# A Householder step moved behind the mixture in the units with experts

## The chip, the cores and the metric

The kernel runs on one core of a Trainium2 chip. The metric is the device time of one execution in microseconds (us). Before the change the median of three runs is 656.6 us (656.21 to 658.63).

## What is computed

The input x has shape (4, 256, 144), the condition (4, 144). Four layers follow one another, each conditioned by vectors made from silu(cond):

```python
x = _L0_cond_ref(x, cond, ...)   # attention with 16 heads of 9, then an MLP 144 -> 576 -> 144
x = _L1_cond_ref(x, cond, ...)   # the same attention, then 4 experts with top-2 gates
x = _L2_cond_ref(x, cond, ...)   # attention with normalised q and k, then an MLP
x = _L3_cond_ref(x, cond, ...)   # x + ((x U) R - x U) U^T
```

In the last layer U comes from a QR decomposition of P (144 x 64), and R is the matrix exponential of a skew matrix made from the condition. U depends on the weights alone, so it can be computed beside the other layers. The experts' layer ends with

```python
cw  = jnp.sum(jax.nn.one_hot(topk_idx, NUM_EXPERTS) * gates[..., None], axis=1)
moe = jnp.einsum('te,etc->tc', cw, eo)
return x + g_mlp[:, None, :] * moe
```

## The kernel before

The work is cut into 12 units, u = 0 to 11: unit u is the attention of layer u // 4 for batch row u % 4 (256 tokens in two tiles of 128). While a unit's attention runs (weights, exp, values, in eight groups g = 0 to 7 of two heads each), the same loop also makes the scores of unit u + 1, the MLP of unit u - 1, and the input, queries and keys of units u + 2 and u + 3. Each engine has its program written out by hand in the same order of units, groups and inner steps i = 0, 1, 2, and engines meet only at semaphores. Matmul results go through rings of PSUM tiles, D (3 slots) and A (2 slots): PE may fill a slot only when its reader has released it, in a fixed order of names.

The MLP done in units 5 to 8 is that of layer 1, with four experts; `several(u)` is true there. In these units PE runs fc1 of expert e in group e + 1 and fc2 of it in group e + 2. DVE's `mixture(u - 1, e)` (lines 1493 to 1515) follows the fc2 of its expert, at i = 1 of groups 2 to 5: two operations that read D and accumulate into `acc` (L1502 or L1504), and for the last expert the product with the gate (L1511) and the sum into x (L1515), which read SBUF alone. Behind it stands a `maxima` of the next unit's scores (L1241), at i = 2. `scores_at` places the pairs of heads: in units 5 to 8 groups 4, 5 and 6 have one pair each, at i = 2, and group 7 none.

The QR decomposition runs as 64 Householder steps, one a group from the second on (all groups but the first in units 1 to 8). Step j is, on DVE in `rotation` (lines 1432 to 1451): `update_rows(j - 1)` (L1306), which waits for POOL's weight of step j - 1 and applies it to Pt; one or two shuffles that spread row j (L1443; two up to j = 31); and two products with sums (L1446, L1449). POOL's `rotation` (lines 812 to 829) then computes the step's scalars in eight operations of 64 x 1, L820 to L829, the last of which gives the weight. In DVE's loop the step stands at i = 0, behind the maxima, the odd maxima and `normalise` of i = 0 and ahead of the mixture.

What else stands around it:

- DVE, end of group 5: `divide(u, 0)` (L1272 to L1281), then `norm_1(u + 3)` (moments, L1160 to L1167). Group 6, i = 0: `normalise` (L1175, L1178). Start of group 7: `cut_input` (L1125 to L1128), then `odd_maxima` (L1251, L1253).
- POOL, in each group: first the step's scalars, then, in group 4 of units 6 to 9, `third_parts(u + 2)` (L783, two operations), in group 6 of the units whose own layer has one expert `gated_mlp(u)` (L806, L809), and at the end of group 5 of the units with experts the rstd for `norm_1` (L774).
- SP: `store_parts(u + 2)` waits for the third parts (L624), `stack_parts(u + 2)` loads them in 24 transfers (L544), then up to nine skew rows (L672, in units 1 to 7), then `load_maxima(u + 1)` (L644), which puts the next unit's row of maxima into QS. PE's first `weights` of the next unit (L1801) wait for that load.
- PE: fc1 (L1989, L1994), fc2 (L2012), scores (L1775), values (L1815), transposes of the normalised input (L1699, L1703), the row of maxima (L1788), the projection (L2025). `keep_clock` (L1659) issues idle matmuls at places set by hand. Small jobs of the matrix exponential ("tay", DVE L1346, PE L1905) begin in unit 8.

Of the kernel before, what the change touches and what calls it, by code (L numbers as in the profile page):

```python
# [5 lines left out]
def cond_sequence_kernel(nc, t, out):  # L6
# [33 lines left out]
    NL, NU = 3, 12  # L40
# [44 lines left out]
    ODD_AT = {4: (0, 4), 7: (4, 8)}  # L85
    GATED_AT = 2, 6
    SPREAD_AT = 3
    VALUES_AT = {2: 0, 4: 1, 6: 2}
    DIVIDE_AT = {5: 0}
    OG, OW = 2, 16  # L90
# [7 lines left out]
    def spread_jobs(u):  # L98
        return [("rs", u, 0), ("rs", u, 1)] if u // B == 2 else []
# [7 lines left out]
    def mlp_end(u):  # L107

        return 1 + EXPERTS[(u - 1) // B] if u >= 1 else 0
# [10 lines left out]
    def several(u):  # L120
        return mlp_end(u) > 3
# [28 lines left out]
    def rotation_jobs(u, g):  # L150


        steps = [("qr", QR_AT[u, g])] if (u, g) in QR_AT else []
        if u == 0:
            return V_JOBS[2 * g:2 * g + 1] + steps, V_JOBS[2 * g + 1:2 * g + 2]
        if u < 2 * B:
            return steps, []
        at = 8 * (u - 2 * B) + g
        basis = T_JOBS[at - T_FROM:at - T_FROM + 1] if at >= T_FROM else []
        if at >= len(EXP_JOBS):  # L160
            at -= len(EXP_JOBS)
            return [], U_JOBS[at] if at < len(U_JOBS) else []
        return steps, [EXP_JOBS[at]] + basis

    def on_array(jobs):
        return [name for name in jobs if name[0] != "qr"]
# [9 lines left out]
    for u in range(NU + 1):  # L176
        for g in range(H // 2):
# [8 lines left out]
            for i in range(3):  # L186
# [4 lines left out]
                if i == 0 and u < NU:  # L191
                    d_order += on_array(rotation_jobs(u, g)[0])
            if g == SPREAD_AT and u + 2 < NU:
                d_order += spread_jobs(u + 2)
# [45 lines left out]
    with ctx:  # L240
# [461 lines left out]
        def _(pool):  # L702
# [74 lines left out]
            def third_parts(u):  # L777

                L = u // B
                for j, (a, b) in enumerate(QKJ[L]):  # L780
                    pool.wait_ge(p2_done, 2 * u + j + 1)
                    remainder(pool, u, j)
                    nc.gpsimd.tensor_tensor(parts[0:CH[L], 2, a:b, :], r1[0:CH[L], a:b, :],  # L783
                                            parts[0:CH[L], 1, a:b, :], ALU.subtract).then_inc(p3_done, 1)
# [73 lines left out]
            for u in range(NU + 1):  # L858
                if u >= 1:
                    deviation(LN_ORDER.index((2, u - 1)))  # L860
                for g in range(H // 2):
                    if u < NU:
                        for name in rotation_jobs(u, g)[0]:
                            rotation(name)
                    if g == 0 and u + 2 < 2 * B or g == SPREAD_AT + 1 and 2 * B <= u + 2 < NU:
                        third_parts(u + 2)
# [12 lines left out]
        def _(act):  # L879
# [60 lines left out]
            def first_parts(u):  # L940

                L, c = u // B, CH[u // B]
                act.wait_ge(parts_out[(u - 1) % 2], 16 * 3 * ((u - 1) // 2 + 1))
                for j, (lo, hi) in enumerate(QKJ[L]):
                    used(act, ("rs", u, j))
                    nc.scalar.copy(parts[0:c, 0, lo:hi, :], qn[:, lo:hi, :]).then_inc(p1_done, 1)
# [10 lines left out]
            def second_casts(u):  # L957

                c = CH[u // B]
                for j, (lo, hi) in enumerate(QKJ[u // B]):  # L960
                    remainder(act, u, j)
                    nc.scalar.copy(parts[0:c, 1, lo:hi, :], r1[0:c, lo:hi, :]).then_inc(p2_done, 1)  # L962
# [8 lines left out]
            def hidden(u, k):  # L971

                L = u // B
                group = hidden_chunks(L)[k]
                name = ("g", u, k)
                e0, c0, rows = group[0]
                n = len(group)
                at = experts_before(u) + e0
                written(act, name)
                if at == 0 and k == 0:  # L980
                    act.wait_ge(v_out, 16 * 4)
                if at >= 2 and c0 == 0:
                    written(act, fc2_job(at - 2))
                release(nc.scalar.activation(G[0:rows, at % 2, c0:c0 + n, :], A(name)[0:rows, 0:n, :],  # L984
                                             ACT.Gelu_apprx_tanh), name)
# [34 lines left out]
            for u in range(NU + 1):  # L1020
                for g in range(H // 2):
# [18 lines left out]
                    for i in range(3):  # L1040
# [4 lines left out]
                        if i >= 1 and u >= 1:  # L1045
                            for e in mlp_at(u - 1, g)[0]:
                                hidden(u - 1, 2 * e + i - 1)
                    if g == SPREAD_AT and 2 * B <= u + 2 < NU:
                        first_parts(u + 2)
                    if g == SPREAD_AT + 1 and 2 * B <= u + 2 < NU:  # L1050
                        second_casts(u + 2)
# [13 lines left out]
        def _(dve):  # L1065
# [116 lines left out]
            def ln_no(kind, u):  # L1182
                return LN_ORDER.index((kind, u))
# [367 lines left out]
            for u in range(NU + 1):  # L1551
                if u >= 1:
                    used(dve, ("proj", u - 1))
                    moments((u - 1) % B)
                    if u == NU:
                        rotate_input(1)
                    normalise(ln_no(2, u - 1), (u - 1) % B)
                if u > B and mlp_input_at(u) == (0, 0):
                    cut_mlp_input(u - 1)
                if 2 * B <= u + 2 < NU:  # L1560
                    variances(u + 2)
                if u > B and mlp_input_at(u) == (0, 1):
                    cut_mlp_input(u - 1)
                for g in range(H // 2):
                    if g == 2 and u >= 1 and (u - 1) // B != 1:
                        if u == NU:
                            rotate(1)
                        cut_mlp_input(u - 1)
                        if u == NU:
                            rotate_input(2)  # L1570
                            rotate(2)
                    if g == H // 2 - 1 and u + 3 < NU:
                        cut_input(u + 3)
                    for i in range(3):
                        if u + 1 < NU:
                            for h in scores_at(u, g, i)[::2]:
                                maxima(u + 1, h)
                            if i == 0 and g in ODD_AT:
                                odd_maxima(u + 1, *ODD_AT[g])
                        if g == 1 and i == 0 and u >= 1 and (u - 1) // B == 1:  # L1580
                            mlp_gates(u - 1)
                        if g == 2 and i == 1 and 2 * B <= u + 2 < NU:
                            inverse_deviations(u + 2)
                        if i == 0 and u + 3 < NU and g == norm_at(u)[1]:
                            normalise(ln_no(1, u + 3), (u + 3) % B)
                        if i == 0 and u < NU:
                            for name in rotation_jobs(u, g)[0]:
                                if name in V_JOBS:
                                    skew_vectors(name)
                                else:  # L1590
                                    rotation(name)
                        if i == 1 and u >= 1:
                            for e in mlp_at(u - 1, g)[1]:
                                mixture(u - 1, e)
                    if g == SPREAD_AT and 2 * B <= u + 2 < NU:
                        second_parts(u + 2)
                    if (u, g) in CUT_AT:
                        cut_weights(CUT_AT[u, g])
                    if g == 2 and u == B:
                        dve.wait_ge(qkv_in[2], 16)  # L1600
                        centre(Wqkv[:, 2, 0:2 * C], gm)
                    if g in DIVIDE_AT and u < NU:
                        divide(u, DIVIDE_AT[g])
                    if u < NU:
                        for name in rotation_jobs(u, g)[1]:
                            if name in V_JOBS:
                                skew_vectors(name)
                            else:
                                rotation(name)
                    if u + 3 < NU and g == norm_at(u)[0]:  # L1610
                        norm_1(u + 3)
                if u == NU - 1:
                    rotate_input(0)
                if u < NU:
                    divide(u, OG - 1)
                if u == NU - 1:
                    rotate(0)
                if u < NU and several(u):
                    residual(u)
                if u + 3 < 2 * B:  # L1620
                    second_parts(u + 3)
                if u < NU and not several(u):
                    residual(u)
# [5 lines left out]
        def _(pe):  # L1629
# [413 lines left out]
            for u in range(NU + 1):  # L2043
                idle = idle_at(u)
                for g in range(H // 2):
# [10 lines left out]
                    for i in range(3):  # L2056
# [9 lines left out]
                        if i == 0 and u < NU:  # L2066
                            for name in on_array(rotation_jobs(u, g)[0]):
                                rotation(name)
                    if g == SPREAD_AT and 2 * B <= u + 2 < NU:
                        deviations(u + 2)  # L2070
# [5 lines left out]
                    if u == NU and g == 2:  # L2076
                        rotate(2)
                    if g in VALUES_AT and u < NU:
                        values(u, VALUES_AT[g])
                    if u < NU:  # L2080
# [62 lines left out]
```

## Time and profile before

| | us |
|---|---|
| median of 3 runs | 656.6 |
| lowest, highest | 656.21, 658.63 |
| profiled execution | 661.1 |
| its span, first to last instruction | 659.4 |
| busy in the span: PE | 503.1 (76%) |
| DVE | 451.2 (68%) |
| ACT | 314.5 (48%) |
| POOL | 276.8 (42%) |

Durations in the rows below are those of the profiled execution. Units with experts take 48.0 to 63.0 us each: unit 5 runs from about 297 to 345 us of the span, unit 6 to 405, unit 7 to 466 and unit 8 to 529.

### The profile page before, as it was taken

What the parts mean: (1) busy time and instruction counts of PE and PEld (TensorE: products, weight loads), DVE (VectorE), ACT (ScalarE), POOL (GpSimd) and SP (SyncE); (2) the same over time, 40 slices, a digit from 0 to 9 for tenths busy, and PEclk for the clock granted to TensorE, in tenths of its full rate; (3) what the DMA queues carried; (4) which work ended last, traced back from release to release, by engine and by line L of the source; (5) the groups of instructions that cost most, each with busy time, mean ns of one, the idle gap of its engine ahead of it and who ended that gap; (6) DMA issues with size and microseconds to landing.
All of it is one profiled execution on the core that took longest, in us unless ns stands there. A gap on an engine that the chain in (4) does not pass through costs nothing.

```text
span 659.4 us, 12080 instructions
## 1 busy us (share of the span) xinstructions
PE 503.1 (76%) x3990; PEld 330.9 (50%) x3990; DVE 451.2 (68%) x1410; ACT 314.5 (48%) x451; POOL 276.8 (42%) x659
## 2 busy tenths in 40 slices
PE   2535677867867868699878957996997688888887
PEld 0301324545444545466646645673675455655554
DVE  7465588888878877776576684667678667557452
ACT  1212523723634526437738743782586284253521
POOL 6310156666656666644443362345245434110200
PEclk9755867978868888888979977895899699699998
DMA  7530621720201202002000020002001101100000
GB/s 194 163 86 2 195 68 24 227 57 12 82 14 29 56 1 58 27 1 82 0 2 1 1 70 13 1 2 82 1 2 45 38 1 29 56 1 1 2 10 27
DMA packets 47519, 29.11 MB, mean 44 GB/s; under 512 B 6036, under 2 KB 45534, under 8 KB 47332
## 3 DMA queue, kind: packets, MB, share of 16 engines
q1 hardware_dynamic: 46486, 27.90, 15.0%
q8 instruction: 32, 0.52, 0.3%
q10 hardware_dynamic: 972, 0.44, 0.2%
q14 instruction: 29, 0.24, 0.1%
HBM read 22.28 MB, written 5.94 MB: 43 GB/s over the span
## 4 chain that ended last, share of the span: by engine, by line
DVE 31%; PE 31%; POOL 16%; issue 12%; SPq 4%; DMA 3%; ACT 2%; ACTq 1%; POOLq 0%; DVEq 0%
PE A L1989 7%; PE D L2012 5%; DVE Pt L1306 3%; DVE vb L1443 3%; DVE nm L1241 3%; DVE xh L1175 3%; PE O L1815 3%; POOL qsc L822 3%; DVE sc L1251 2%; POOL qsc L827 2%; PE D L1775 2%; POOL rstd L774 2%; PE D L1659 2%; POOL qsc L828 2%; POOL qsc L826 2%
## 5 line engine op out<-in xcount | busy, mean ns | idle before, releaser
L1030 ACT ACTIVATE PT<-A 128x1024 f32<-128x1024 f32 x96 | 98.1, 1022 | 68.8 <-PE A L1801 68.1
L954 ACT CAST sc<-D 128x512 bf16<-128x512 f32 x96 | 56.0, 583 | 95.5 <-PE D L1775 95.4
L1659 PE MATMUL D<-ident 128*128 128x128 f32 x512 | 83.8, 321 | 19.4 <-DVE nm L1241 19.1
L1659 PEld LDWEIGHTS D<-ident 128*128 128x128 f32 x512 | 74.1, 226 | 32.7 <-DVE nm L1241 23.3
L820 POOL TENSOR_SCALAR qsc<-vb 64x1 f32<-64x1 f32 x64 | 19.3, 301 | 160.0 <-DVE vb L1443 160.0
L1989 PE MATMUL A<-h2T,W 128*128 128x256 f32 (+1 forms) x240 | 81.4, 432 | 1.5 <-ACT G L984 1.4
L1241 DVE TENSOR_REDUCE nm<-D 128x2 bf16<-128x512 f32 x96 | 66.3, 691 | 19.3 <-PE D L1775 18.4
L1775 PE MATMUL D<-KS,QS 54*128 54x256 bf16 x384 | 42.3, 301 | 45.3 <-DVE nm L1241 38.3
L1815 PE MATMUL O<-PT,V 128*32 128x256 f32 x768 | 62.7, 448 | 1.0 <-ACT PT L1030 0.5
L1306 DVE SCALAR_TENSOR_TENSOR Pt<-vb,qsc,Pt 64x143 f32<-64x143 f32 (+31 forms) x64 | 32.9, 514 | 27.2 <-POOL qsc L829 27.0
L774 POOL TENSOR_TENSOR rstd<-ve,mhalf 128x2 f32<-128x2 f32 x24 | 16.9, 706 | 79.1 <-DVE ve L1167 79.1
L1989 PEld LDWEIGHTS A<-h2T,W 128*128 128x128 f32 (+1 forms) x240 | 38.1, 200 | 20.7 <-issue 13.1
L1775 PEld LDWEIGHTS D<-KS,QS 54*128 54x128 bf16 x384 | 13.7, 97 | 64.9 <-issue 35.2
L1801 PE MATMUL A<-QS,KS 55*128 55x256 bf16 x384 | 41.4, 297 | 4.9 <-DMA QS<-nmT 4.3
L2012 PE MATMUL D<-W,G 128*128 128x144 f32 (+1 forms) x320 | 44.3, 287 | 0.0
L783 POOL TENSOR_TENSOR parts<-r,parts 96x512 bf16<-96x512 f32 (+2 forms) x24 | 23.5, 996 | 47.9 <-ACT parts L962 47.9
L2012 PEld LDWEIGHTS D<-W,G 128*128 128x128 f32 (+1 forms) x320 | 40.9, 190 | 3.7 <-issue 0.8
L984 ACT ACTIVATE G<-A 128x1024 f32<-128x1024 f32 (+1 forms) x48 | 33.5, 702 | 17.8 <-PE A L1994 17.0
L822 POOL TENSOR_TENSOR qsc<-qsc,phalf 64x1 f32<-64x1 f32 x64 | 38.8, 606 | 5.6 <-POOL qsc L820 0.4
L827 POOL TENSOR_TENSOR qsc<-qsc,mone 64x1 f32<-64x1 f32 x64 | 37.1, 580 | 5.3
L1994 PE MATMUL A<-h2S,W1S 99*128 99x256 bf16 (+1 forms) x120 | 35.1, 292 | 3.0 <-DVE h2S L1128 3.0
L1815 PEld LDWEIGHTS O<-PT,V 128*32 128x32 f32 x768 | 25.2, 122 | 21.8 <-issue 14.4
(279 smaller groups left out, 1023.7 us busy)
## 6 DMA issues: line engine op xcount, KB each, us to landing
parts_scratch<-parts SPq DMA_DIRECT2D x36, 144.0 KB
QS<-parts_scratch SPq DMA_DIRECT2D x144, 36.0 KB
KS<-parts_scratch SPq DMA_DIRECT2D x132, 36.0 KB
W<-in_L_cond_w_dram SPq DMA_DIRECT2D x10, 288.0 KB
gates<-gates_scratch SPq DMA_DIRECT2D x3, 576.0 KB, 5.4
W<-in_L_cond_W_dram SPq DMA_DIRECT2D x1, 1134.0 KB
WF<-in_L_cond_w_dram SPq DMA_DIRECT2D x5, 216.0 KB
x<-in_x_dram SPq DMA_DIRECT2D x4, 144.0 KB, 3.9
```

Source lines behind the costliest of these rows:

```text
L822: link(nc.gpsimd.tensor_tensor(norm, qsc[:, 0:1], phalf[0:DR, :], ALU.pow))
L827: link(nc.gpsimd.tensor_tensor(g, g, mone[:, :], ALU.pow))
L954: release(nc.scalar.copy(sc[:, h // 2, :, :], D(name)[:, :].rearrange("p (n k) -> p n k", n=NT)), name)
L1030: release(nc.scalar.activation(PT[:, n % NPT, :, :], A(name)[:, :, :], ACT.Exp, scale=SCALE), name)
L1241: release(nc.vector.tensor_reduce(nm[u % 2][:, :, h // 2], D(name)[:, :].rearrange("p (n k) -> p n k", n=NT), AX.X, ALU.max, negate=True), ...
L1306: nc.vector.scalar_tensor_tensor(Pt[:, j + 1:C], vb[:, j + 1:C], w, Pt[:, j + 1:C], ALU.mult, ALU.add).then_inc(qr_done, 1)
L1659: mm(into, ident[:, :], ident[:, :], start=True, stop=True)
L1775: last = mm(d[e][:, k * T:(k + 1) * T], QS[i][rows, h // 2, k * P:(k + 1) * P], KS[i][rows, h // 2, :], start=True, stop=True)
L1801: last = mm(a[:, 2 * e + k, :], KS[i][rows, g, k * P:(k + 1) * P], QS[i][rows, g, :], start=True, stop=True)
L1815: last = mm(O[32 * j:32 * j + 32, :], V[u % 3][:, k, 4 * q + j, :], PT[:, (2 * n + j // 2) % NPT, 2 * (j % 2) + k, :], start=e == 0 and k ...
L1989: mm(o, W1[L][:, e, c * P:c * P + rows], h2T[:, :], start=True, stop=False)
L2012: last = mm(o, G[0:rows, at % 2, c, k * P:(k + 1) * P], w2[0:rows, c, :], start=c == 0, stop=c == FC)
```

## The change

In the units for which `several(u)` is true, DVE issues the Householder step at i = 2, behind the maxima and the mixture, in the groups from index 4 on (the fifth to the eighth). Elsewhere it stays at i = 0. The programs of the other engines are the same.

```diff
     SPREAD_AT = 3
+    STEP_LAST_FROM = 4
     VALUES_AT = {2: 0, 4: 1, 6: 2}
...
                         if i == 0 and u + 3 < NU and g == norm_at(u)[1]:
                             normalise(ln_no(1, u + 3), (u + 3) % B)
-                        if i == 0 and u < NU:
+                        if i == (2 if several(u) and g >= STEP_LAST_FROM else 0) and u < NU:
                             for name in rotation_jobs(u, g)[0]:
                                 if name in V_JOBS:
                                     skew_vectors(name)
                                 else:
                                     rotation(name)
                         if i == 1 and u >= 1:
                             for e in mlp_at(u - 1, g)[1]:
                                 mixture(u - 1, e)
```

## Rows read from the trace of the kernel before

**Rows 1.** The page: the chain that ended last, shares by engine.
```profile
DVE 31%; PE 31%; POOL 16%; issue 12%; SPq 4%; DMA 3%; ACT 2%; ACTq 1%; POOLq 0%; DVEq 0%
```
**Rows 2.** Timeline, DVE, unit 5: start us, us, instruction [idle before, releaser].
```profile
327.39 0.64 DVE L1504 SCALAR_TENSOR_TENSOR acc<-D,cw,acc 128x144 f32<-128x144 f32 x2 [2.52 <-PE D L2012]
...
329.54 0.44 DVE L1272 STREAM_TRANSPOSE ob<-O 128x256 f32<-128x256 f32 x1
...
333.88 0.31 DVE L1306 SCALAR_TENSOR_TENSOR Pt<-vb,qsc,Pt 64x106 f32<-64x106 f32 x1
...
334.99 0.69 DVE L1241 TENSOR_REDUCE nm<-D 128x2 bf16<-128x512 f32 x1
```
**Rows 3.** Timeline, POOL, unit 6.
```profile
377.01 0.29 POOL L820 TENSOR_SCALAR qsc<-vb 64x1 f32<-64x1 f32 x1 [7.52 <-DVE vb L1443]
...
380.34 2.27 POOL L783 TENSOR_TENSOR parts<-r,parts 72x512 bf16<-72x512 f32 x2
383.19 0.28 POOL L820 TENSOR_SCALAR qsc<-vb 64x1 f32<-64x1 f32 x1 [0.58 <-DVE vb L1443]
...
386.98 0.33 POOL L829 TENSOR_SCALAR qsc<-qsc,below 64x1 f32<-64x1 f32 x1
388.44 0.70 POOL L774 TENSOR_TENSOR rstd<-ve,mhalf 128x2 f32<-128x2 f32 x1 [1.12 <-DVE ve L1167]
```
**Rows 4.** Timeline, SP queue, unit 6.
```profile
396.58 5.40 SPq L672 DMA_DIRECT2D Up<-skew_scratch  x9
402.08 1.33 SPq L644 DMA_DIRECT2D QS<-nmT  x2
```
**Rows 5.** Timeline, PE, unit 6.
```profile
379.87 2.72 PE L2012 MATMUL D<-W,G 128*128 128x144 f32 x20
...
404.59 0.61 PE L1801 MATMUL A<-QS,KS 55*128 55x256 bf16 x4 [3.43 <-DMA QS<-nmT]
```
**Rows 6.** Timeline, PE, end of unit 7.
```profile
465.77 0.39 PE L1801 MATMUL A<-QS,KS 55*128 55x256 bf16 x4 [0.83 <-DMA QS<-nmT]
```
**Rows 7.** Timeline, DVE, unit 6.
```profile
376.23 0.31 DVE L1306 SCALAR_TENSOR_TENSOR Pt<-vb,qsc,Pt 64x101 f32<-64x101 f32 x1
...
378.32 0.70 DVE L1241 TENSOR_REDUCE nm<-D 128x2 bf16<-128x512 f32 x1
380.41 2.32 DVE L1306 SCALAR_TENSOR_TENSOR Pt<-vb,qsc,Pt 64x100 f32<-64x100 f32 x1 [1.39 <-POOL qsc L829]
...
383.51 0.63 DVE L1504 SCALAR_TENSOR_TENSOR acc<-D,cw,acc 128x144 f32<-128x144 f32 x2
...
385.64 0.44 DVE L1272 STREAM_TRANSPOSE ob<-O 128x256 f32<-128x256 f32 x1
```
**Rows 8.** Timeline, POOL, unit 5.
```profile
332.33 0.70 POOL L774 TENSOR_TENSOR rstd<-ve,mhalf 128x2 f32<-128x2 f32 x1 [4.49 <-DVE ve L1167]
```
**Rows 9.** Timeline, DVE, unit 8.
```profile
501.34 0.29 DVE L1346 SCALAR_TENSOR_TENSOR E<-D,id 128x128 f32<-128x128 f32 x1 [1.02 <-PE D L1905]
...
515.14 2.16 DVE L1125 CAST cut<-hF 96x256 bf16<-96x256 f32 x1 [1.98 <-ACT hF L893]
```
**Rows 10.** Timeline, POOL, unit 8.
```profile
501.43 2.27 POOL L783 TENSOR_TENSOR parts<-r,parts 72x512 bf16<-72x512 f32 x2
...
516.67 0.48 POOL L809 TENSOR_TENSOR W2g<-W,gates 65x144 f32<-65x144 f32 x1
```
**Rows 11.** Tile acc: one line's instructions, ns min/median/max, first and last start.
```profile
L1511 DVE TENSOR_TENSOR acc<-acc,gates x4: 459/459/459, 328.1 to 505.2; 128x288 f32<-128x288 f32 x4
```
**Rows 12.** Timeline, PE, unit 8.
```profile
513.02 0.60 PE L1699 MATMUL D<-ident,xh 128*128 128x128 f32 x2 [3.74 <-DVE nm L1241]
```
**Rows 13.** Windows over the tails of units 5, 7, 8: busy us, then PEclk.
```profile
339.70:344.00 4.30, 4.10 (x37) 1.00 0.01 2
...
458.30:463.90 5.60, 5.57 (x37) 0.67 0.05 11
520.70:527.50 6.80, 6.78 (x38) 0.55 0.01 1
```

## The prediction

> **What bounds the kernel now.** I read the page first, then the chain of waits through units 5 to 8, then the timelines of DVE, POOL, SyncE's queue (SP) and PE over the end of each of these units. On the page no engine holds the span: the chain that ended last is 31% DVE, 31% PE, 16% POOL [rows 1]. So a step of DVE costs its length only where DVE is the last to arrive, and the question is where that is. In a unit with experts there are two stretches. Up to the last fc2 PE sets the pace: DVE stands idle 2.52 us before the mixture of the last expert, until PE releases it [rows 2]. After that mixture nothing of PE is left in the way, and the chain runs along DVE: mixture, the gate's product, the sum into x, a maxima, divide, moments, the rstd on POOL, normalise, transposes, cut, the odd maxima, then the values, the projection and the residual. The reader is to see that a Householder step ahead of the last mixture lies in PE's shadow, and that one behind it does not.
>
> In unit 6 a second chain is decisive. POOL makes the third parts of unit 8's queries and keys behind the scalar work of the step of group 4; when it is done the SP queue stores the parts, loads 24 stacks, then nine skew rows, and only then the row of maxima for the next unit [rows 3, 4]. PE waits 3.43 us for exactly this load before the first weights of unit 7 [rows 5]. In unit 7 the same wait is 0.83 us [rows 6].
>
> **Which steps really move.** The diff names groups 4 to 7 of units 5 to 8, sixteen steps. In group 7 nothing stands between i = 0 and i = 2 (no maxima, no mixture), so four of them stay. Twelve move: in group 4 behind the third mixture and a maxima, in group 5 behind the fourth mixture (with gate product and x sum) and a maxima, in group 6 behind a maxima alone. Nothing is added or removed: the same DVE instructions, the same eight POOL ones per step, no DMA and no matmul. A step occupies DVE from 333.88 to 334.99, 1.1 us [rows 2]. Its POOL part begins 0.78 us after its start (376.23 to 377.01) and lasts until what follows it on POOL starts, at 380.34 [rows 3, 7]: 3.33 us; I take 3.4. So the weight for the next step is ready 4.2 us after a step starts.
>
> **Group 6.** The step goes behind one maxima; both end before hF arrives for the cut in units 5 to 7. Cost nothing; the cover is the wait for the transposes and ACT. Unit 8 is different and comes last.
>
> **Group 4, unit 5.** The step stood in the idle time before the third mixture and goes to about the place of the next step, ahead of the 2.52 us of idle time before the fourth [rows 2]. The next unit's parts are not on POOL in this group here. Cost nothing.
>
> **Group 5, unit 5.** The step leaves that idle time and stands at 329.54, ahead of divide [rows 2]: divide and moments go 1.1 us later. POOL has the step's chain ahead of the rstd in its own order, so the rstd can start only at 329.54 + 4.2 + 0.1 = 333.8, against 332.33 now [rows 8]. What is late next is the normalise, and the whole rest of the unit. **+1.5 us** (bounds: 1.1 if POOL is not waited for, 2.2 if its chain takes the 4.1 us it takes from 383.19 to 387.31 in unit 6 [rows 3], where DVE works beside it).
>
> **Groups 4 and 5, unit 6.** Now the step starts at 376.23. Its new place is behind the maxima of 378.32, thus at 378.93: 2.7 us later [rows 7]. The third parts stand behind it on POOL, start at 380.34 + 2.7 = 383.04 and end at 385.3 instead of 382.6 [rows 3]. The SP queue is full from there to the load of the maxima's row (nine skew rows end at 401.98, the load begins at 402.08) [rows 4], so PE gets its row 2.7 us later: 404.59 becomes 407.3 [rows 5].
> Beside it the DVE chain: the last fc2 is complete at 379.87 + 2.72 = 382.59 [rows 5], so the mixture starts at 382.6, not at 383.51, a gain of 0.9, and the next step no longer waits 1.39 us for POOL nor takes 2.32 us. That 2.32 is the third parts' doing: a DVE operation with both inputs in SBUF that starts 0.07 us into them ends 0.12 us after them [rows 3, 7], where one that reads PSUM took its 0.29 us (501.34) across the start of the same POOL operation in unit 8 (501.43) [rows 9, 10]. The hold doesn't go away, it changes its victim: the mixture's own two operations read PSUM and pass, but the gate product, both inputs in SBUF, would start at 383.28, inside the third parts. It ends about 385.6, the x sum 386.1, the maxima 386.6, and the step begins there; divide at 387.7 instead of 385.64 (+2.1), rstd at 386.6 + 4.3 = 390.9 instead of 388.44 (+2.5) [rows 3, 7]. Both chains run in parallel, and the later one counts: **+2.7 us**.
> For the gate product I weighed two readings. Its own row says 459 ns at least and at most, but it never stood beside a large POOL operation [rows 11]; the row of the step's update, an operation of the same kind of inputs, shows the hold, and I go by that. [...]
>
> **Unit 7** repeats unit 6 to 0.1 us (SP's nine skew rows too, the last ones). Its SP chain had 0.83 us over the other [rows 6], so the two land together: **+2.7 us** (bounds 2.4 and 3.2).
>
> **Unit 8.** Up to the rstd the DVE chain is that of unit 6, +2.5. SP has no skew rows left and is off the path. Two things come back. Here PE's transposes of the normalised input waited for the maxima behind the step of group 6 (3.74 us, released by nm) [rows 12]; the maxima now stands ahead of the step, 1.06 us sooner. And the cut, 2.16 us instead of 0.29 because POOL was gating W2 until 517.15 [rows 9, 10], now comes before that; the odd maxima may be caught by it in its place. Counted from the normalise, the odd maxima's reduce comes some 1.8 us sooner, an estimate from these rows (bounds 0 and 2.9). **+0.7 us.**
>
> **Sum:** 1.5 + 2.7 + 2.7 + 0.7 = +7.6 us. The profiled execution took 661.1 us (span 659.4), 4.5 above the median of the runs; the durations are its own, and I add the sum to the median: 656.6 + 7.6 = **664.2 us**. The bounds of the terms give 5.0 (1.1 + 2.7 + 2.4 - 0.4 less 0.8 for the DVE hold) and 11, thus 661.6 to 667.6. A measurement of this kernel can tell about 0.5%, 3.3 us, from no change.
>
> **Rivals.**
> - *The gate product isn't held.* Then units 6 and 7 remain at +2.7 (the SP queue), and unit 8 ends at +1.0 - 1.8 = -0.8: sum 1.5 + 5.4 - 0.8 = 6.1, 662.7 us. For it: that operation's row; against: the update's.
> - [...]
> - *No change.* The SP queue and the late step cost as above, but the clock of the tails of units 7 and 8 rises (5.6 and 6.8 us to 4.3, together 3.8) and unit 8 gives back its full 2.9: 7.6 - 3.8 - 1.1 = 2.7: 659.3 us.
> - *Faster.* The place is the last mixture: in units 6 and 7 it gains 0.9 us each when no step stands in front. If the third parts' later end were covered on SP, and the step of group 5 lay in a wait instead of ahead of divide, the tails at the higher clock would add 3.8: -5.6, 651.0 us. It decides if SP has more than 2.7 us of slack before the maxima's row. The 3.43 us that PE waits for that row [rows 5] speak against it.
> - *The change does less than it says* is certain for four of sixteen steps and is in the sum.
>
> **How the numbers follow.** Forecast as worked out 0.50; gate product not held 0.16; lower clock 0.17; no change 0.11; faster 0.06. The range takes in the first three with their bounds and reaches into the fourth: 660.0 to 668.5 us. Faster by over 0.5% 0.06, within 0.5% 0.10, slower by over 0.5% 0.84 (a little of the fourth case lies past the bound).
>
> **What the changed profile would show.** The group-4 step of unit 6 starting after the maxima of mixture three; third parts ending 2.7 us later against the last fc2; the update (L1306) of units 6 to 8 down to 0.33 us and the gate product (L1511) up to over 2 us; the step of group 5 directly ahead of divide and POOL's rstd released at its own chain's end; the load of the maxima's row in units 6 and 7 still right behind the skew rows, and PE's wait for it no shorter. I am wrong if PE's wait for that row vanishes, if step 5 falls into a DVE wait, or if the unit lengths of 5 to 8 grow by less than 5 us together.

## The result and the profile after

The changed kernel takes 667.15 us (median of 4 runs) beside 657.62 us for the kernel before; the ratio is 1.0145, with a 95% interval of 1.0109 to 1.0181. It is slower, by 7.2 to 11.9 us with 9.5 as the difference of the medians, where 7.6 was forecast. The profiled execution took 668.46 us, its span is 666.7, 7.3 above the one of before. Line numbers behind the inserted line are one higher: L1511 of before is L1512. In the experiments that insert more lines they are up to three higher: L1452 of one of them is the step's second product, L1449 of before.

DVE's share of the chain that ended last went down, POOL's and the SP queue's went up (compare [rows 1]). Page of the changed kernel, chain that ended last:

```profile
PE 30%; DVE 27%; POOL 17%; issue 13%; SPq 6%; DMA 3%; ACT 2%; ACTq 1%; POOLq 0%; DVEq 0%
```

Unit 5, DVE, where POOL isn't busy with parts (answers to [rows 2]; start, us, instruction, idle before):

```profile
329.10 0.64 DVE L1505 SCALAR_TENSOR_TENSOR acc<-D,cw,acc 128x144 f32<-128x144 f32 x2 [2.52 <-PE D L2013]
...
331.25 0.31 DVE L1307 SCALAR_TENSOR_TENSOR Pt<-vb,qsc,Pt 64x107 f32<-64x107 f32 x1
...
332.35 0.44 DVE L1273 STREAM_TRANSPOSE ob<-O 128x256 f32<-128x256 f32 x1
```

The idle time ahead of the last mixture is still 2.52 us: PE sets the pace up to there, as before. The step of group 5 now lies between the maxima and divide, 1.1 us long. And POOL's rstd starts with no idle time before it, right behind the step's last scalar, 335.46 - 331.25 = 4.2 us after the step's start (answers to [rows 8], where POOL stood idle 4.49 us):

```profile
335.16 0.34 POOL L830 TENSOR_SCALAR qsc<-qsc,below 64x1 f32<-64x1 f32 x1
335.46 0.71 POOL L775 TENSOR_TENSOR rstd<-ve,mhalf 128x2 f32<-128x2 f32 x1
```

Unit 6, DVE (answers to [rows 7]):

```profile
382.01 0.31 DVE L1307 SCALAR_TENSOR_TENSOR Pt<-vb,qsc,Pt 64x101 f32<-64x101 f32 x1
...
385.71 0.64 DVE L1505 SCALAR_TENSOR_TENSOR acc<-D,cw,acc 128x144 f32<-128x144 f32 x2 [2.54 <-PE D L2013]
386.39 2.31 DVE L1512 TENSOR_TENSOR acc<-acc,gates 128x288 f32<-128x288 f32 x1
388.74 0.46 DVE L1516 TENSOR_TENSOR x<-x,acc 128x288 f32<-128x288 f32 x1
...
389.71 0.30 DVE L1307 SCALAR_TENSOR_TENSOR Pt<-vb,qsc,Pt 64x100 f32<-64x100 f32 x1
```

Unit 6, POOL (answers to [rows 3]):

```profile
386.13 2.26 POOL L784 TENSOR_TENSOR parts<-r,parts 72x512 bf16<-72x512 f32 x2
...
393.91 0.71 POOL L775 TENSOR_TENSOR rstd<-ve,mhalf 128x2 f32<-128x2 f32 x1
```

Read them together. The step of group 4 starts only at 382.01, POOL's scalars follow, and behind them the third parts start at 386.13. Before, they started 2.2 us ahead of the end of the last fc2 (380.34 against 382.59); now 0.5 us behind it. So they lie beside the gate product. That takes 2.31 us in units 6 and 7 and 1.91 in unit 8, instead of 0.46, while the update, which took 2.32 us in [rows 7], is back to 0.30. The two mixture operations ahead of it, which read PSUM, took their usual 0.64 us, but they ended before the third parts' stretch was well begun, so they show nothing here.

Unit 6, SP queue and PE (answer to [rows 4, 5]):

```profile
402.04 5.40 SPq L673 DMA_DIRECT2D Up<-skew_scratch  x9
407.55 1.33 SPq L645 DMA_DIRECT2D QS<-nmT  x2
```
```profile
410.06 0.61 PE L1802 MATMUL A<-QS,KS 55*128 55x256 bf16 x4 [3.48 <-DMA QS<-nmT]
```

The load still comes right behind the nine skew rows, and PE's wait for it didn't get shorter. Unit 8, DVE and POOL (answers to [rows 9, 10]):

```profile
525.62 0.29 DVE L1126 CAST cut<-hF 96x256 bf16<-96x256 f32 x1 [1.02 <-ACT hF L894]
...
527.30 3.02 DVE L1252 TENSOR_TENSOR sc<-sc 128x1024 bf16<-128x1024 bf16 x2
```
```profile
528.20 1.39 POOL L807 TENSOR_TENSOR W2g<-W,gates 128x576 f32<-128x576 f32 x1
529.55 0.48 POOL L810 TENSOR_TENSOR W2g<-W,gates 65x144 f32<-65x144 f32 x1
```

The cut is free of POOL's gating of W2, and the odd maxima are caught by it instead: 3.02 us for a pair that takes 1.15 to 1.2 elsewhere. They end at 530.3, some 0.3 us behind the gating.

**Where the time went.** A unit can be cut at the starts of five instructions: residual of the unit before (L1265), count of the gates (L1465), gate product (L1511), divide (L1272), PE's transposes of the row of maxima (L1788), residual. The differences of these starts, in us, before / after:

| | start of unit | to gate product | to divide | to maxima row | tail | unit |
|---|---|---|---|---|---|---|
| unit 5 | 8.2 / 8.2 | 29.1 / 29.1 | 1.5 / 2.6 | 10.2 / 10.5 | 4.3 / 4.3 | +1.35 |
| unit 6 | 8.1 / 8.1 | 32.0 / 31.2 | 1.5 / 4.4 | 10.2 / 10.5 | 4.3 / 4.3 | +2.3 |
| unit 7 | 14.0 / 14.0 | 32.5 / 31.5 | 1.5 / 4.4 | 10.2 / 10.5 | 5.6 / 4.3 | +0.9 |
| unit 8 | 8.6 / 11.5 | 32.7 / 32.2 | 1.5 / 4.0 | 14.0 / 13.2 | 6.8 / 5.5 | +2.8 |

Together +7.45 us from the residual of unit 4 to that of unit 8. The three middle columns hold the moved steps: +1.4, +2.35, +2.2 and +1.2, together 7.1. The first and the last hold PE's wait for the row of maxima and PE's clock: over the tail of unit 7 the granted clock was 0.67 before and 1.00 after, over that of unit 8 0.55 and 0.69.

Outside of these units the two profiles differ too, where the change touches nothing: the residual of unit 4 comes 1.7 us later in the changed kernel (292.50 against 290.77), and what follows the residual of unit 8 is 1.9 us shorter (129.98 against 131.86). A second pair of profiles, taken up below, shows the same two numbers. PE's granted clock differs in both places, for instance 0.50 to 0.68 before against 1.00 after over 12 us from 32 us behind the residual of unit 8 on; why is not shown. They cancel to 0.2 us.

### The profile page after: what moved, and what is told of

Read it like the earlier page. It is cut to its first block, busy times and chain, and to the rows that moved or that the text cites. A ratio compares the mean times of both kernels' runs of the same rounds, so it can differ in the third digit from the quotient of the medians.

```text
span 666.7 us, 12080 instructions
## 1 busy us (share of the span) xinstructions
PE 500.4 (75%) x3990; PEld 328.7 (49%) x3990; DVE 450.6 (68%) x1410; ACT 314.9 (47%) x451; POOL 277.1 (42%) x659
## 4 chain that ended last, share of the span: by engine, by line
PE 30%; DVE 27%; POOL 17%; issue 13%; SPq 6%; DMA 3%; ACT 2%; ACTq 1%; POOLq 0%; DVEq 0%
PE A L1990 7%; PE D L2013 6%; DVE nm L1242 3%; DVE vb L1444 3%; POOL qsc L823 3%; DVE Pt L1307 3%; SPq L545 3%; DVE xh L1176 2%; POOL qsc L828 2%; DVE sc L1252 2%; PE D L1776 2%; PE O L1816 2%; PE D L1660 2%; POOL rstd L775 2%; POOL qsc L829 2%
## 5 line engine op out<-in xcount | busy, mean ns | idle before, releaser
L1990 PE MATMUL A<-h2T,W 128*128 128x256 f32 (+1 forms) x240 | 79.4, 423 | 1.5 <-ACT G L985 1.4
L1307 DVE SCALAR_TENSOR_TENSOR Pt<-vb,qsc,Pt 64x143 f32<-64x143 f32 (+31 forms) x64 | 26.9, 421 | 24.8 <-POOL qsc L830 24.3
```

The lines of the kernel that those rows point to most:

```text
L1307: nc.vector.scalar_tensor_tensor(Pt[:, j + 1:C], vb[:, j + 1:C], w, Pt[:, j + 1:C], ALU.mult, ALU.add).then_inc(qr_done, 1)
L1990: mm(o, W1[L][:, e, c * P:c * P + rows], h2T[:, :], start=True, stop=False)
```

## The experiments

Ten runs, each compared with the kernel before on the same chip. They take the change apart, edit the two neighbours that it met, and repeat both kernels (the repeats are one execution each).

**The moves of one group each.** Three kernels, differing in one number from:

```diff
-                        if i == (2 if several(u) and g >= STEP_LAST_FROM else 0) and u < NU:
+                        if i == (2 if several(u) and g == 4 else 0) and u < NU:
```

Group 4 alone. Expected:

> Of the twelve moves only the four of group 4 are made. My theory (POOL and the SP queue stand behind this step; the update of group 5 is held again by the third parts): unit 5 grows by 1.6 us, because the step of group 5, still ahead of the last mixture, now waits for the scalars of the step before it; in units 6 and 7 the third parts come 2.7 us later against the last fc2, the update takes 2.3 us again and the last mixture starts 2.7 us late; unit 8 grows by 2.9. Sum +9 to +10 us against the kernel before, thus no better than all twelve moves. The rival (only the SP queue counts, DVE has room): +2.7 in units 6 and 7 each, +5.4 us. If the position of the group-4 step were free: 0.

Measured: 666.34 us, ratio 1.0150 (1.0117 to 1.0184), +9.9 by the ratio: as expected, and as slow as the whole change. Unit 6, DVE of this kernel:

```profile
381.38 0.31 DVE L1307 SCALAR_TENSOR_TENSOR Pt<-vb,qsc,Pt 64x101 f32<-64x101 f32 x1
...
385.55 2.31 DVE L1307 SCALAR_TENSOR_TENSOR Pt<-vb,qsc,Pt 64x100 f32<-64x100 f32 x1 [3.01 <-POOL qsc L830]
...
388.64 0.63 DVE L1505 SCALAR_TENSOR_TENSOR acc<-D,cw,acc 128x144 f32<-128x144 f32 x2
```

The next step waits 3.01 us for the scalars of this one, is then held 2.31 us by the third parts, and the last mixture waits behind both. The stretch to the gate product grows by 2.7, 2.2 and 2.7 us in units 6 to 8, and by 0.8 in unit 5, where 1.6 was expected: 8.4 us together.

Group 5 alone. Expected:

> Only the four moves of group 5 are made. My theory: the third parts and the load of the maxima's row stay where they were; unit 5 grows by 1.5 us (the step stands ahead of divide, the rstd waits for its scalars); in units 6 to 8 the last mixture starts 0.9, 0.9 and 0.3 us sooner, no operation is held, divide comes 0.3 to 0.8 us later and the rstd 0.7 to 1.1; in unit 6 this hides in PE's wait for the row of maxima, which shrinks from 3.4 to about 2.8 us. Sum +2 to +3.5 us. Rival (the step of group 5 is what costs in every unit, 1.5 to 2.5 us each): +6 to +9. Rival (it fell into a DVE wait): 0.

Measured: 657.44 us, ratio 1.0007 (0.9988 to 1.0026), thus -0.8 to +1.7 us, below the +2 to +3.5 that I expected. The middle columns, +1.5, +0.55, 0.0 and +0.9, together 3.0, are inside that range; no operation is held by the third parts. Unit 6, DVE:

```profile
385.96 0.64 DVE L1505 SCALAR_TENSOR_TENSOR acc<-D,cw,acc 128x144 f32<-128x144 f32 x2 [3.62 <-PE D L2013]
386.64 0.46 DVE L1512 TENSOR_TENSOR acc<-acc,gates 128x288 f32<-128x288 f32 x1
```

PE's wait for the row of maxima at the end of unit 6 is 2.10 us, where 2.8 was expected. The time as a whole is below what these columns give; in this profile the start of unit 7 is short, 8.9 us at a granted clock of 1.00 against 14.0 us at 0.63. What that is worth is taken up with the repeats.

Group 6 alone. Expected:

> Only the four moves of group 6 are made. My theory: units 5 to 7 unchanged; in unit 8 PE's transposes of the normalised input come 1.0 us sooner and the cut isn't held by POOL's gating of W2 (2.16 us back to 0.3), the odd maxima perhaps in its place: -1 to -2.5 us in that unit, so 0 to -2.5 us in all. Rival (a step behind the maxima delays the cut): +0.5 to +1 us a unit, +2 to +4 us.

Measured: 651.88 us, ratio 0.9924 (0.9896 to 0.9953): 5 us faster than the kernel before, twice the most that was expected. So one of the three moves is a gain. Unit 8 of this kernel, DVE and PE:

```profile
510.50 0.29 DVE L1126 CAST cut<-hF 96x256 bf16<-96x256 f32 x1 [0.57 <-ACT hF L894]
...
512.18 1.18 DVE L1252 TENSOR_TENSOR sc<-sc 128x1024 bf16<-128x1024 bf16 x2
...
513.99 1.50 DVE L1307 SCALAR_TENSOR_TENSOR Pt<-vb,qsc,Pt 64x84 f32<-64x84 f32 x1
```
```profile
508.75 0.44 PE L1700 MATMUL D<-ident,xh 128*128 128x128 f32 x2 [2.70 <-DVE nm L1242]
...
514.23 0.22 PE L1789 MATMUL D<-identb,nm 128*16 128x128 bf16 x1 [0.74 <-DVE nm L1254]
```

PE's wait of 3.74 us [rows 12] is 2.70, neither the cut nor the odd maxima are held, and POOL's gating of W2 now catches the update of group 7 (1.50 us), which costs PE no more than a wait of 0.87 us for divide's output. Divide to the row of maxima takes 10.8 us instead of 14.0. PE's wait before the tail is 0.74 us instead of 3.30, and the tail runs at a granted clock of 1.00 in this profile. Windows over the tail of unit 8, of this kernel and, for comparison, of the changed one (stretch, its length, busy us by engine, granted clock):

```profile
514.20:519.50 5.30, 4.40 (x38) 3.09 (x39) 3.71 (x12) 1.53 (x3) 4.10 (x10) 1.00 0.05 15
```
```profile
531.20:536.70 5.50, 5.50 (x38) 3.82 (x39) 2.55 (x12) 1.53 (x3) 2.83 (x8) 0.69 0.01 2
```

**Is that gain unit 8's alone?** `g == 6` for `u == 2 * B` only, one step of 64:

> Only one step moves: group 6 of unit 8. If the gain of the group-6 moves (-5.4 us measured) comes from unit 8 alone (transposes sooner, cut not held, values at the higher clock there), this gives -4 to -5.5 us with the divide-to-maxima-row stretch of unit 8 down from 14.0 to about 10.8 us. If part of it came from the clock at the start of unit 7, which no step of group 6 touches by my theory, the gain is -3 to -5 and that part varies from run to run. Rival (the gain is made in units 5 to 7): 0 to -1.

Measured: 651.96 us, ratio 0.9920 (0.9896 to 0.9944), -5.3 us by the ratio. Divide to the row of maxima is 10.8 us, the tail 5.3 instead of 6.8: 4.8 of the gain are there. The other three steps of group 6 are worth nothing that can be measured (the two intervals reach 2 us to either side).

Do the three moves add up? By the times +9.9, +0.5 and -5.0 give +5.4 us, where all together cost 9.5; the difference is about what the four intervals leave open. By the middle columns 8.4, 3.0 and -3.9 give 7.5, against 7.1. They add up nearly, but not unit by unit: in unit 8 of the changed kernel the odd maxima are held 1.85 us, here they are not, and divide to the row of maxima is 13.2 us there and 10.8 here.

**The third parts ahead of the step's scalars on POOL**, in the changed kernel:

```diff
+                    if g == SPREAD_AT + 1 and 2 * B <= u + 2 < NU:
+                        third_parts(u + 2)
                     if u < NU:
                         for name in rotation_jobs(u, g)[0]:
                             rotation(name)
-                    if g == 0 and u + 2 < 2 * B or g == SPREAD_AT + 1 and 2 * B <= u + 2 < NU:
+                    if g == 0 and u + 2 < 2 * B:
                         third_parts(u + 2)
```

> The changed kernel, with the third parts of group 4 ahead of the step's scalars on POOL (units 6 to 9). My theory: the third parts start as soon as ACT's second casts are there, about 5 us before the last fc2 ends, instead of beside its end; the gate product is back to 0.46 us, the odd maxima of group 4 may be held up to 2 us in PE's shadow; the load of the maxima's row is no longer bound by the skew rows and PE's wait for it (3.48 us in unit 6, 2.40 in unit 7) falls below 0.5. Unit 5 keeps its +1.5, unit 6 falls to -2 to -3 against before, unit 7 to -0.5 to +0.5, unit 8 to -1 to +0.5: within 2 us of the kernel before, 7 to 10 us under the changed one. Rival (the step of group 5 ahead of divide is the cost, SP hides): it stays at +5 us or more.

Measured: 658.01 us, ratio to the kernel before 1.0014 (0.9991 to 1.0036): nearly 9 of the 9.5 us that the change costs are gone, with all moves of DVE in place. In units 5 to 8 PE waits for no row of maxima any more, and the gate product is back at 0.46 to 0.48 us. Two details of the expectation were wrong. Unit 6, POOL and DVE:

```profile
380.93 2.29 POOL L784 TENSOR_TENSOR parts<-r,parts 72x512 bf16<-72x512 f32 x2 [10.32 <-ACT parts L965]
```
```profile
380.95 1.25 DVE L1452 CUSTOM_DVE_ANT_0 Wada<-Pt,vb 64x101 f32<-64x101 f32 x1
...
384.42 0.48 DVE L1514 TENSOR_TENSOR acc<-acc,gates 128x288 f32<-128x288 f32 x1
...
386.71 0.32 DVE L1309 SCALAR_TENSOR_TENSOR Pt<-vb,qsc,Pt 64x100 f32<-64x100 f32 x1 [0.71 <-POOL qsc L830]
```

The third parts don't start 5 us sooner but only as ACT's casts arrive, 2.8 us before the last fc2 ends. They now catch the step's second product (1.25 us instead of 0.25), which is over 1.5 us before the last mixture can start. The scalars start behind them, so the next step waits 0.71 us, and that wait lies behind the gate product and ahead of divide, where it counts: gate product to divide takes 3.4, 3.7 and 2.8 us in units 6 to 8, against 2.5 in the kernel with group 5 alone.

What the edit gives back is of two kinds. The middle columns of the four units are together 180.9 us in this kernel, 184.0 and 183.9 in the two profiles of the changed kernel and 176.9 and 175.9 in the two of the kernel before: 3 us come back, and 4 to 5 us of the change are still there. What makes up for them is the start of the four units, together 32.9 us against 38.8 and 38.0 before. The kernel before pays waits for the row of maxima too (3.43 and 0.83 us, in its second profile 1.87 and 2.73), and this edit takes them away. So the tie with the kernel before doesn't show that the third parts were the whole cost. The same edit to the kernel before, which would tell, is not among the runs.

**The row of maxima ahead of the skew rows, in unit 6.** SP's loop gets

```diff
+                row_first = u == 6
+                if row_first:
+                    load_maxima(u + 1)
                 if u >= 1:
                     for r in range(9 * u - 9, min(9 * u, DR - 1)):
                         skew_row(r)
...
-                if u + 1 < NU:
+                if u + 1 < NU and not row_first:
                     load_maxima(u + 1)
```

in three kernels. The kernel before with it:

> The kernel before, with the SP queue's load of the next unit's maxima ahead of the nine skew rows in unit 6 alone. My theory: PE's wait of 3.43 us at the start of unit 7 vanishes, and the first 9.6 us of unit 7 that ran at the lower clock behind it shrink to about 6: -3 to -6 us in all. Rival (the normalised input of unit 6's MLP arrives just as late, so PE waits for it instead): 0 to -1.5 us.

Measured: 655.62 us, ratio 0.9982 (0.9961 to 1.0003). My expectation missed; the rival's 0 to -1.5 us held, though not its reason. SP queue of this kernel:

```profile
396.45 1.33 SPq L644 DMA_DIRECT2D QS<-nmT  x2
397.82 5.39 SPq L672 DMA_DIRECT2D Up<-skew_scratch  x9
```

The wait for unit 7's row is gone and the start of unit 7 takes 8.05 us at a granted clock of 1.00, instead of 14.0 us at 0.63. The start of unit 8 takes 11.0 us, with a wait of 2.03 us for its own row; the two profiles of the kernel before have 8.6 and 11.7 there. The tail of unit 6 took 6.0 us at 0.64 instead of 4.3 at 1.00.

The changed kernel with it:

> The changed kernel with the same edit. My theory: the late third parts cost through the SP queue in unit 6, so PE's wait of 3.48 us goes and with it the low clock behind it, but the DVE chain of unit 6 (gate product held, step ahead of divide, together +2.4 us) stays, and unit 7 and 8 too: 667 falls by 3 to 6 us, and the distance to the kernel before with the same edit stays +7 to +9 us, carried by DVE. Rival (the SP queue is what makes the change slow in unit 6): the distance to the edited kernel before falls by 2.7 us, to about +6.

Measured: 660.96 us, ratio 1.0079 (1.0046 to 1.0112). It falls by 6.2 us between the medians, but the distance to the kernel before with the same edit is 5.3 us (6.4 by the ratios), nearer to the rival's 6 than to my 7 to 9. The two medians are of 12 runs that reach over 6 and 9 us, so this distance is itself uncertain by 2 to 3 us and decides nothing between the two. By stretches the DVE part is untouched: the middle columns differ by 1.7, 2.3, 2.35 and 0.95 us, 7.3 in all. In unit 6 taking SP's chain away leaves DVE's 2.3.

The moves of group 6 with it, the version that the runs point to:

> The moves of group 6 alone, with the row of maxima ahead of the skew rows in unit 6: the version that the other runs point to. If the two gains add, -8 to -10 us against the kernel before (647 to 649); with group 6 alone at 651.9, PE's wait there was only 1.92 us, so -1.5 to -3 us under it is what I expect: 649 to 650.5. Rival: no further gain, 652.

Measured: 650.05 us, ratio 0.9901 (0.9869 to 0.9933): 6.5 us faster than the kernel before, inside the 649 to 650.5 that I expected. It beats both kernels; against group 6 alone (0.9924) the intervals overlap, so the row's part in it isn't shown. In its profile PE waits 0.61 us before the tail of unit 8, as short as with group 6 alone, and yet the tail took 6.6 us at a granted clock of 0.57. So the short wait doesn't by itself keep the clock of the tail, and 1.5 of the 4.8 us found for group 6 above belong to some executions only.

**Both kernels once more.** The start of unit 7 took 14.0 us in the profiles of before and after and 8 to 10 in all others so far. Is it the kernel's? Expected of the kernel before:

> The kernel before, unchanged, for a second profile. My theory: the stretches that are read as the change's own (gate count to gate product, gate product to divide, divide to the row of maxima) repeat to 0.3 us (32.0, 1.47, 10.2 in unit 6), while the start of unit 7 (13.96 us) and the tails (5.63 and 6.82 in units 7 and 8) may come out as 8 to 10 and 4.3, since they hang on the granted clock. Rival (the slow start of unit 7 belongs to the kernel): 13.5 to 14.5 again.

and of the changed one:

> The changed kernel, unchanged, for a second profile. My theory: 1.1 us more between gate product and divide in unit 5 and 2.9, 2.9 and 2.5 in units 6 to 8, to 0.3 us as in the first profile; PE waits for the row of maxima in units 6 and 7 whenever the tail ran at the higher clock; start of unit 7 between 9 and 14. Rival: the same stretches change by over 0.5 us between executions, and the attribution by stretches falls.

Measured (one run each): 657.25 and 664.35 us. The middle columns repeat within 0.35 us but for the stretch to the gate product in units 7 and 8 of the kernel before (32.48 and 31.95; 32.67 and 32.23), which miss the 0.3 that I expected. The start of unit 7 is 10.1 us before and 10.5 after. So 4 us of it belonged to the one execution, not to the kernel. Windows over the start of unit 7 in the first profile of before, and in that of group 6 alone:

```profile
400.20:414.10 13.90, 10.47 (x54) 7.28 (x53) 4.76 (x15) 5.23 (x9) 0.70 (x1) 0.63 0.00 1
```
```profile
402.70:411.40 8.70, 6.71 (x56) 4.66 (x55) 4.79 (x15) 5.13 (x9) 0.79 (x2) 1.00 0.01 1
```

Nearly the same matmuls (54 and 56) keep PE busy 10.5 us at a granted clock of 0.63 and 6.7 at 1.00. The repeats also show the SP queue's price as the pair sees it. PE's waits for the row, before:

```profile
402.54 0.39 PE L1801 MATMUL A<-QS,KS 55*128 55x256 bf16 x4 [1.87 <-DMA QS<-nmT]
...
461.46 0.61 PE L1801 MATMUL A<-QS,KS 55*128 55x256 bf16 x4 [2.73 <-DMA QS<-nmT]
```

and after:

```profile
408.46 0.39 PE L1802 MATMUL A<-QS,KS 55*128 55x256 bf16 x4 [2.22 <-DMA QS<-nmT]
...
469.73 0.39 PE L1802 MATMUL A<-QS,KS 55*128 55x256 bf16 x4 [2.69 <-DMA QS<-nmT]
```

DVE's chain brings 2.4 us in unit 6, and the wait grows by 0.35 on top: 2.7, what the third parts come late (39.0 us behind the residual of unit 5 instead of 36.3). From the residual of unit 4 to that of unit 8 the second pair differs by 7.2 us, the first by 7.45.

## Why the prediction was right

The sign came out, the size nearly, and the holds and waits of units 5 and 6 where they were forecast. The terms of units 7 and 8 were mis-sized. Point by point.

- *What moves.* Twelve of sixteen steps. Group 7's are where they were.
- *Unit 5, +1.5:* measured 1.35 and 1.46 in the two pairs, 1.1 ahead of divide and 0.3 for POOL's rstd behind the step's scalars, which are done 4.2 us after the step's start.
- *Unit 6, +2.7:* 2.4 along DVE in both pairs, and 0.05 and 0.35 more in PE's wait for the row of maxima: 2.4 and 2.7. The gate product is held, 2.31 us against 0.46; the rival that it would pass is out. With the third parts moved ahead the hold and the waits vanish, but 4 to 5 us along DVE stay, and part of what comes back is a wait that the kernel before pays too. The row-first kernels leave the DVE part standing.
- *The hold* shows on three operations of DVE with two inputs in SBUF: the update (2.32 us instead of 0.31), the gate product (2.31 instead of 0.46), the pair of odd maxima (3.02 instead of 1.18). Beside the start of the third parts an operation that reads PSUM took its 0.29 us [rows 9, 10]. That two inputs in SBUF are the condition isn't shown: the cut, with one input, took 2.16 us instead of 0.29 beside POOL's gating of W2. The gate product's own row in the trace of before (459 ns) would have been the wrong one to go by.
- *Unit 7, +2.7 with bounds 2.4 and 3.2:* mis-sized. The middle columns give 2.2 and 2.4. In the second pair the wait for its row didn't grow (2.73 and 2.69). In the first it grew from 0.83 to 2.40 us: the tail of unit 7 took 4.3 us instead of 5.6 and the start of unit 8 11.5 instead of 8.6, 1.6 us net, which comes on top of the 2.2 and leads past the upper bound. Two executions don't tell which is the rule.
- *Unit 8, +0.7:* +0.65 in the second pair, by other shares than written. DVE's part was 1.2 in the first pair and 1.8 in the second; in it the step of group 6 gave back 0.85 where I had estimated 1.8, since the odd maxima were held 1.85 us; 1.1 to 1.3 came back in the tail, 5.5 us instead of 6.7 to 6.8, a term that the forecast didn't have; two edited kernels with the same wait of 2.64 us before that tail took 6.4 and 6.6 us for it (granted clock 0.59 and 0.57 against 0.69), so it isn't shown to be the change's. By units the first pair gives +2.8, with the longer start named under unit 7. The gain of that step by itself was mis-sized the other way: 3.2 us, bounded by 2.9, and 1.5 more from the tail in two of three profiles.
- *The case of the lower clock* (0.17) is not borne out. PE's idle time before the tail grew by 0.3 to 0.6 us in units 5 and 6 (1.10 to 1.66 us in unit 5 and 1.57 to 1.85 in unit 6 in the first pair), their tails stayed at 4.3 us at a granted clock of 1.00, and in unit 8 the tail got faster, 5.5 us at 0.69 against 6.8 at 0.55 [rows 13]. No run shows that a longer wait of PE lowers the clock behind it: with group 6 alone PE waited 1.92 us before the first weights of unit 7, and the start of that unit ran at 1.00.
- *The sum*, 7.6 us, is 7.2 to 7.45 by the spans between residuals of the same execution pair. That it fits so closely is in part luck: in the first pair unit 7 comes 1.8 us under its term and unit 8 2.1 over it, in the second unit 8 fits only by a tail that the forecast left out, and the differences ahead of and behind these units, +1.7 and -1.9 us, which the forecast put at nothing, cancel. Its upper bound is added up wrong: the bounds of the terms give 2.2 + 2.7 + 3.2 + 2.5 = 10.6, not 11. The medians differ by 9.5, with an interval that reaches down to 7.2. Whether the 2 us between are chance or a lower clock more often in the changed kernel stays open: single executions of one kernel differ by up to 7 us (653.8 to 660.5 for the kernel before), and profiles of two of them aren't enough for a frequency.

## What to carry to other kernels

A piece of side work moved past a wait on one engine moves, on every engine that follows it, whatever is queued behind it. The cost here was DVE's 1.1 us ahead of divide in each unit, and with it POOL's third parts, written behind the step's scalars, which came 2.7 us late in unit 6 and held the gate product (2.31 us instead of 0.46). Before moving something, list what the other engines have behind its followers and try the late one in the first place there: moving the third parts up on POOL took back nearly 9 of 9.5 us, though part of that is a wait that the kernel before had as well; an edit that repairs a change should be tried on the kernel before too. And test the parts of such a change one by one: of its three moves, each made alone, one was a loss of 10 us, one about nothing, and one a gain of 5, made by a single step.

## What the runs showed of the hardware

- In these runs the hold between POOL and DVE mostly wasn't removed by moving either; it found the next DVE operation with its inputs in SBUF. The exception is group 5 alone, where the third parts met none: DVE stood idle 3.62 us before the last mixture of unit 6, and the gate product took its 0.46 us. POOL's two tensor_tensor operations of 1.15 us (third parts) made the step's update 2.3 us, or the gate product 2.3. The step's product with sum took 1.25 us beside them: it ended at 382.20, 0.15 us behind the start of the second of the two (382.05), so it was held by the first alone, while the update was held through both. As for the other POOL work, the gating of W2 made the cut, a cast with one input, 2.16 us instead of 0.29, or the odd maxima 3.02, or the update 1.50. It cost as much as somebody waited for the held operation.
- The granted clock differs between executions in stretches of the same work: the tail of units 5 to 7 took 4.3 us at 1.00 or 5.4 to 6.9 at 0.71 to 0.55, that of unit 8 5.3 at 1.00 to 6.8 at 0.55, and the start of unit 7 8.1 us at 1.00 to 14.0 at 0.63 in kernels with the same order on SP and POOL. In unit 7 a slow tail was hidden by the wait for the row: with 5.6 us of tail PE waited 0.83 us, with 4.3 it waited 2.73. So a gain of a few us read from one profile needs the other stretches of that profile beside it.
